# Summing the squares of the hidden tiles: GpSimd's accumulating DMAs and TensorE in place of VectorE

## The chip, the cores and the metric

One Trainium2 chip, all 8 of its cores. Each core has one of the eight sequences (512 tokens of 512 channels) and all weights, and no core talks to another. The metric is the device time of the slowest core in microseconds, median over the runs.

## The reference

All of it is one block: an attention-like part (WKV scan) with a layer norm and modulation, then a feed-forward part. The change lies in the feed-forward part:

```python
wq_gu = ternary_quant(w_gate_up)            # groups of 64: scale = mean |w|, w -> round(w / scale) clipped, times scale
gu = jnp.einsum('bsd,hd->bsh', x, wq_gu)
gate, up = jnp.split(gu, 2, axis=-1)
h = jax.nn.silu(gate) * up                  # 512 tokens x 2048
hn = rms_norm(h)                            # h * rsqrt(mean(h * h) + eps), over the 2048
return jnp.einsum('bsh,dh->bsd', hn, ternary_quant(w_proj))
...
x = x + gb * _L0_ffn_ref(h, ...)
```

The kernel multiplies the unnormalised h by the projection and scales the result by the root afterwards, so it needs the sum of squares of h for each token only at the end.

## The kernel before

The program of each engine is written out by hand, with semaphores between them. The first 106 us are layer norm, the modulation vectors, key, value and receptance products, the scan and the output projection of the attention part. The rest is the feed-forward part.

**The hidden loop.** h has 2048 columns, worked as NJ = 16 tiles j of 128 (partitions) by 512 tokens. In iteration j TensorE computes the two products of tile j (`up_tile(2j)` the gate, `up_tile(2j+1)` the up half, 8 matmuls each, since h2 is held as a high and a low part), then the projection of tile j-2 (`down_tile`, 8 matmuls). In between stand up to three `mean_of_groups`, small products that give the group scales of weight pieces quantized for later tiles. Three units of 512 columns are quantized per iteration ("pieces"; a block has two).

- ScalarE in iteration j: SiLU of the gate half into `sg` (L827), copies of group means (L637), absolute value and sign of raw weights (L622, L625), then the rounded high part of tile j-1 (`split_hid`, L805) and its square (`square`, L811) into the two-deep ring `hid_sq`; tile 0's goes straight into `ssq`.
- VectorE: the product `hid` (L1110), the quantization of one or two blocks (six instructions each: L904, L909, L913, L919, L926, L932), the low part of tile j-1 (`split_hid_lo`, L1088), and `add_squares(j-1)` (L1095), which adds `hid_sq` to `ssq`. Iterations 10 and 12 have two modulation sums more each (L884).
- GpSimd: one DMA for each quantized block, which widens it from bf16 into the weight tiles `wq_gu` (six deep) or `wq_proj` (`widen`, L1179). It waits for VectorE's sign product of that block. `q_abs`, the source, is a ring of five: ScalarE's absolute value of block q waits until the widening of block q-5 has landed.
- SyncE: the raw weights, one load of 512 KB per block into a ring of three (L340).

**The end.** After the loop TensorE broadcasts the gate row gb into bank 7 (L395), does the projections of tiles 14 and 15 for the first 128 tokens, and then sums `ssq` over its partitions: 4 products with a column of ones (L610), one per 128 tokens. Then come the other three output tiles (`down_tile`, L500). VectorE turns the sum into the mean (`ms`, L1151), GpSimd takes the power -1/2 (`inv`, L1256), and VectorE (output tiles 0 and 3) or ScalarE and GpSimd (1 and 2, L853, L1259) scale and add the residual; SyncE stores each tile of 256 KB.

`wv` is a buffer of the scan stage (128 x 512 f32), free in the hidden loop; `num_done` counts the scans that read it.

Of the kernel before, what the change touches and what calls it, by code (L numbers as in the profile page):

```python
# [9 lines left out]
ALU = mybir.AluOpType  # L10
# [3 lines left out]
P = 128  # L14
# [3 lines left out]
KD = D // P  # L18
TT = T // P
HALF = T // 2  # L20
GROUP = 64
NJ = HID // P
# [33 lines left out]
N_BLOCKS = len(BLOCKS)  # L56
# [4 lines left out]
LATE_BLOCKS = range(3, ATTN_BLOCKS)  # L61
# [24 lines left out]
MEAN_BANK = 7  # L86
# [9 lines left out]
def attn_ffn_block(nc, x, c_row, wmod_t, w_kvr, w_o, blocks, decay_in, first_in, out):  # L96
# [4 lines left out]
    with ExitStack() as ctx:  # L101
        def sem(name):
            return ctx.enter_context(nc.semaphore(name))

        def keep(name, shape, dt, stack=ctx):
            return stack.enter_context(nc.sbuf_tensor(name, shape, dt))

        bank = [ctx.enter_context(nc.psum_tensor(f"bank{n}", [P, PIECE], F32)) for n in range(8)]
# [34 lines left out]
        hid = keep("hid", [P, 2, T], F32)  # L143
        hid_sq = keep("hid_sq", [P, 2, T], F32)
        ssq = keep("ssq", [P, T], F32)
# [5 lines left out]
        wv = keep("wv", [P, T], F32)  # L151
# [9 lines left out]
        ones = keep("ones", [P, P], F32)  # L161
# [68 lines left out]
        num_done = sem("num_done")  # L230
# [28 lines left out]
        hi_ready = sem("hi_ready")  # L259
        lo_ready = sem("lo_ready")  # L260
        sq_ready = sem("sq_ready")
        ssq_ready = sem("ssq_ready")
        down_done = sem("down_done")
        ssq_filled = sem("ssq_filled")
        ms_ready = sem("ms_ready")
# [32 lines left out]
        def beside(j, first, count):  # L298

            return range(min(first + PIECES * max(j - 1, 0), count), min(first + PIECES * j, count))  # L300

        def pieces_beside(j):
            return beside(j, 2 * ATTN_BLOCKS, 2 * N_BLOCKS)
# [5 lines left out]
        def columns_2_bank(n, k):  # L309

            return bank[T2_BANKS[n][k // 2]][:, (k % 2) * HALF:(k % 2 + 1) * HALF]

        def half_of(rows, k, n):

            return rows[:, k, n * HALF:(n + 1) * HALF]
# [65 lines left out]
        def _(pe):  # L381
# [116 lines left out]
            def down_tile(j, t):  # L498
                for part in range(2):
                    mm = nc.tensor.matmul(bank[t][:], hid_s[:, j % RING_HID, part, t * P:(t + 1) * P],  # L500
                                          wq_proj[:, j // 2, j % 2, :],
                                          start=(j == 0 and part == 0), stop=(j == NJ - 1 and part == 1))
                return mm

            def wait_down(j):
                wait_wq(pe, POSITION["proj", j // 2])
                pe.wait_ge(lo_ready, j + 1)

            def hold_clock(count, into):

                for _ in range(count):
                    nc.tensor.matmul(bank[into][:, 0:P], group_mean[:], group_mean[:], start=True, stop=True)
# [3 lines left out]
            for t in range(TT):  # L516
                pe.wait_ge(xn_ready, t + 1)
                for k in range(KD):
                    mm = nc.tensor.transpose(bank[T1_BANKS[k]][:, t * P:(t + 1) * P], xn1[:, t, k * P:(k + 1) * P], ident[:])
# [52 lines left out]
            for j in range(NJ):  # L572
# [11 lines left out]
                if j >= 2:  # L584
                    wait_down(j - 2)
                    for t in range(TT):
                        mm = down_tile(j - 2, t)
# [12 lines left out]
            for t in range(TT):  # L600
                down_tile(NJ - 2, t)
                if t == 0:
                    wait_down(NJ - 1)
                down_tile(NJ - 1, t).then_inc(out_filled, 1)
                if t == 0:

                    pe.wait_ge(bcast_read, 2)
                    pe.wait_ge(ssq_ready, NJ - 1)
                    for s in range(TT):
                        mm = nc.tensor.matmul(bank[MEAN_BANK][:, s:s + 1], ssq[:, s * P:(s + 1) * P], ones[:, 0:1],  # L610
                                              start=True, stop=True)
                    mm.then_inc(ssq_filled, 1)

        @block.scalar
        def _(act):
# [188 lines left out]
                nc.scalar.activation(hid_s[:, j % RING_HID, 0, :], hid[:, j % 2, :], ACT.Copy).then_inc(hi_ready, 1)  # L805

            def square(j):
                if j >= 3:

                    act.wait_ge(ssq_ready, j - 2)  # L810
                nc.scalar.activation(ssq[:] if j == 0 else hid_sq[:, j % 2, :], hid[:, j % 2, :],  # L811
                                     ACT.Square).then_inc(sq_ready, 1)

            def weight_step(u):
# [42 lines left out]
        def _(dve):  # L857
# [63 lines left out]
            def mask(q):  # L921

                a = q_abs[:, q % RING_Q, :]
                dve.wait_ge(mask_ready, q + 1)
                dve.wait_ge(value_ready, q + 1)
                nc.vector.tensor_tensor(a, a, q_mask[:], ALU.mult).then_inc(masked, 1)  # L926
# [8 lines left out]
            def begin(q):  # L935
                clamp_scale(q)
                mask(q - 1)
# [150 lines left out]
                nc.vector.tensor_tensor(hid_s[:, j % RING_HID, 1, :], hid[:, j % 2, :],  # L1088
                                        hid_s[:, j % RING_HID, 0, :].bitcast(F32), ALU.subtract).then_inc(lo_ready, 1)

            def add_squares(j):
                dve.wait_ge(sq_ready, j + 1)
                if j > 1:
                    dve.wait_ge(ssq_ready, j - 1)
                nc.vector.tensor_tensor(ssq[:], ssq[:], hid_sq[:, j % 2, :], ALU.add).then_inc(ssq_ready, 1)  # L1095

            for j in range(NJ):
                late = LATE_BLOCKS[j:j + 1]
                for q in late:
                    begin(q)  # L1100
                if j == NJ - 2:
                    mask(N_BLOCKS - 1)
                    signed(N_BLOCKS - 1)
                dve.wait_ge(up_filled, 2 * j + 2)
                dve.wait_ge(silu_ready, j + 1)
                if j >= 2:

                    dve.wait_ge(lo_ready, j - 1)
                    dve.wait_ge(sq_ready, j - 1)
                nc.vector.tensor_tensor(hid[:, j % 2, :], bank[UP_BANKS[(2 * j + 1) % 3]][:], sg[:, j % 2, :],  # L1110
                                        ALU.mult).then_inc(hid_ready, 1)
                for q in late:
                    finish(q)
                whole = [p // 2 for p in pieces_beside(j) if p % 2]
                for q in whole[:1]:
                    begin(q)
                    finish(q)
                if j > 0:
                    split_hid_lo(j - 1)
                if j > 1:  # L1120
                    add_squares(j - 1)
                for q in whole[1:]:
                    begin(q)
                    finish(q)
                for n in GB_BESIDE.get(j, ()):
                    modulation(n)
                if j == NJ - 2:
                    dve.wait_ge(mod_done, GA[-1] + 1 + len(VECTOR_CB) + KD)
                    clamp(1, GB)

            split_hid_lo(NJ - 1)
            add_squares(NJ - 1)

            def scale_out(t):
# [22 lines left out]
        def _(pool):  # L1159
# [16 lines left out]
            def widen(q):  # L1176
                dst = quantized_place(pool, q)
                pool.wait_ge(signed_ready, q + 1)
                nc.gpsimd.dma_start(dst, q_abs[:, q % RING_Q, :]).then_inc(wq_landed[q % RING_Q], 16)  # L1179
# [70 lines left out]
                    nc.gpsimd.tensor_tensor(half_of(h2[:, 1], k, n), column, half_of(h2[:, 0], k, n).bitcast(F32),  # L1250
                                            ALU.subtract).then_inc(h2_lo_ready, 1)

            for q in range(1, N_BLOCKS):
                widen(q)
            pool.wait_ge(ms_ready, 1)
            nc.gpsimd.tensor_tensor(inv[:], ms[:], minus_half[:], ALU.pow).then_inc(inv_ready, 1)  # L1256
            for n, t in enumerate(POOL_OUT):
# [37 lines left out]
```

## Time and profile before

| | |
|---|---|
| median of 2 runs | 238.15 us (237.2 to 239.11) |
| profiled execution, time | 238.25 us |
| profiled execution, span of the slowest core (core 2) | 236.5 us |
| spans of the 8 cores | 232.0 to 236.5 us |
| TensorE busy, core 2 | 194.4 us (82%) |
| VectorE busy | 204.9 us (87%) |
| ScalarE busy | 138.9 us (59%) |
| GpSimd busy | 76.5 us (32%) |
| mean granted clock of TensorE, core 2 | 0.795 |

The profile is of one execution, and its page is of the slowest core; the span is the time from the first to the last instruction, so it is a little less than the run's time. Busy shares are means over stages with different limits. A matmul's end is modelled, and neighbours in a row overlap, so sums of their durations exceed the time from the first to the last. In the chain of work that ended last the pieces don't overlap.

### The profile page before, as it was taken

What the parts mean: (1) busy time and instruction counts of PE and PEld (TensorE: products, weight loads), DVE (VectorE), ACT (ScalarE), POOL (GpSimd) and SP (SyncE); (2) the same over time, 40 slices, a digit from 0 to 9 for tenths busy, and PEclk for the clock granted to TensorE, in tenths of its full rate; (3) what the DMA queues carried; (4) which work ended last, traced back from release to release, by engine and by line L of the source; (5) the groups of instructions that cost most, each with busy time, mean ns of one, the idle gap of its engine ahead of it and who ended that gap; (6) DMA issues with size and microseconds to landing.
All of it is one profiled execution on the core that took longest, in us unless ns stands there. A gap on an engine that the chain in (4) does not pass through costs nothing.

```text
span 236.5 us, 2751 instructions; the slowest of 8 cores (232.0 to 236.5 us)
## 1 busy us (share of the span) xinstructions
PE 194.4 (82%) x864; PEld 150.8 (64%) x864; DVE 204.9 (87%) x314; ACT 138.9 (59%) x223; POOL 76.5 (32%) x72
## 2 busy tenths in 40 slices
PE   7419999159951983998496999999999999998991
PEld 7419787047841762787374777777777777776880
DVE  3369999999999998868929997999999999999673
ACT  2015766077670535485375788898888898842431
POOL 1123987049970990148101000010001000010014
PEclk9955999959875686688668688888888888888998
DMA  6999999702201070220346397475957755234304
GB/s 155 154 335 273 328 333 329 270 1 91 89 12 78 0 266 3 89 89 0 129 115 230 104 252 240 161 252 143 336 177 226 238 150 188 89 107 143 105 3 179
DMA packets 12782, 38.19 MB, mean 162 GB/s; under 512 B 1504, under 2 KB 1504, under 8 KB 12640
## 3 DMA queue, kind: packets, MB, share of 16 engines
q1 hardware_dynamic: 9312, 25.44, 36.2%
q0 software_dynamic: 3456, 12.58, 15.7%
q8 instruction: 7, 0.11, 0.2%
q14 instruction: 7, 0.06, 0.1%
HBM read 24.38 MB, written 1.05 MB: 108 GB/s over the span
## 4 chain that ended last, share of the span: by engine, by line
DVE 43%; PE 39%; DMA 6%; issue 6%; POOL 2%; ACT 1%; SPq 1%; POOLq 1%; DVEq 0%; ACTq 0%
PE bank L476 19%; PE bank L500 10%; DVE den L1008 6%; DMA wmod_sb<-in_wmod_t 5%; DVE wmod_sb L884 5%; DVE num L1014 4%; DVE q_scale L909 4%; PE bank L388 3%; DVE q_mask L913 3%; DVE q_abs L919 3%; DVE den L997 3%; DVE kw L992 2%; PE bank L451 2%; DVE q_abs L932 2%; DVE q_scale L904 2%
## 5 line engine op out<-in xcount | busy, mean ns | idle before, releaser
L476 PE MATMUL bank<-h,wq_gu 128*128 128x512 f32 x240 | 72.3, 459 | 3.0 <-DMA wq_gu<-q_abs 3.0
L476 PEld LDWEIGHTS bank<-h,wq_gu 128*128 128x128 f32 x240 | 54.1, 226 | 14.0 <-DMA wq_gu<-q_abs 3.3
L500 PE MATMUL bank<-wq_proj,hid_s 128*128 128x512 f32 x128 | 41.7, 469 | 3.4 <-DVE hid_s L1088 3.4
L637 ACT ACTIVATE q_scale<-bank 128x512 bf16<-128x512 f32 x48 | 28.5, 593 | 15.9 <-PE bank L388 15.9
L500 PEld LDWEIGHTS bank<-wq_proj,hid_s 128*128 128x128 f32 x128 | 27.3, 217 | 8.6 <-DMA wq_proj<-q_abs 2.5
L1179 POOL DMA_DIRECT2D wq_gu<-q_abs x16 | 8.8, 550 | 60.9 <-DVE q_abs L932 50.6
L622 ACT ACTIVATE q_abs<-raw 128x1024 bf16<-128x1024 f32 x24 | 25.3, 1054 | 5.0 <-DMA wq_proj<-q_abs 2.7
L625 ACT ACTIVATE q_sign<-raw 128x1024 bf16<-128x1024 f32 x24 | 25.3, 1053 | 0.0
L451 PE MATMUL bank<-wo_hi,rw 128*128 128x512 f32 x32 | 14.7, 553 | 12.0 <-issue 7.5
L388 PE MATMUL bank<-q_abs,group_mean 128*128 128x512 bf16 x48 | 21.6, 450 | 0.0
L827 ACT ACTIVATE sg<-bank 128x512 f32<-128x512 f32 x16 | 9.6, 599 | 19.2 <-PE bank L476 17.1
L444 PE MATMUL bank<-h,kvr_hi 128*128 128x512 f32 x72 | 20.8, 429 | 0.0
L884 DVE CUSTOM_DVE_ANT_0 wmod_sb<-wmod_sb,c_silu 128x512 f32<-128x512 f32 x18 | 17.1, 988 | 3.8 <-DMA wmod_sb<-in_wmod_t 3.8
L1110 DVE TENSOR_TENSOR hid<-bank,sg 128x512 f32<-128x512 f32 x16 | 11.0, 686 | 9.8 <-PE bank L476 9.6
L932 DVE TENSOR_TENSOR q_abs<-q_abs,q_sign 128x1024 bf16<-128x1024 bf16 x24 | 17.9, 745 | 0.1
L926 DVE TENSOR_TENSOR q_abs<-q_abs,q_mask 128x1024 bf16<-128x1024 bf16 x24 | 17.8, 744 | 0.1
L1173 POOL TENSOR_TENSOR kvr_lo<-kvr_raw,kvr_hi 128x512 fp32r<-128x512 f32 (+2 forms) x6 | 15.4, 2569 | 7.9 <-ACT kvr_hi L643 7.9
L909 DVE TENSOR_TENSOR q_scale<-q_scale,q_abs 128x1024 bf16<-128x1024 bf16 x24 | 17.9, 744 | 0.0
L451 PEld LDWEIGHTS bank<-wo_hi,rw 128*128 128x128 f32 x32 | 8.5, 272 | 14.7 <-issue 12.9
L919 DVE TENSOR_TENSOR q_abs<-q_abs,q_scale 128x1024 bf16<-128x1024 bf16 x24 | 17.5, 728 | 0.0
L913 DVE TENSOR_TENSOR q_mask<-q_scale,q_abs 128x1024 bf16<-128x1024 bf16 x24 | 17.3, 722 | 0.0
L444 PEld LDWEIGHTS bank<-h,kvr_hi 128*128 128x128 f32 x72 | 14.8, 208 | 2.9
(101 smaller groups left out, 335.1 us busy)
## 6 DMA issues: line engine op xcount, KB each, us to landing
raw<-in_blocks SPq DMA_DIRECT2D x24, 512.0 KB, 3.8
wq_gu<-q_abs POOLq DMA_DIRECT2D x16, 512.0 KB, 4.1
wmod_sb<-in_wmod_t SPq DMA_DIRECT2D x12, 512.0 KB, 8.6
wq_proj<-q_abs POOLq DMA_DIRECT2D x8, 512.0 KB, 3.5
kvr_raw<-in_w_kvr SPq DMA_DIRECT2D x2, 768.0 KB, 9.6
xs<-in_x SPq DMA_DIRECT2D x4, 256.0 KB, 4.5
kvr_raw<-in_w_kvr SPq DMA_DIRECT2D x2, 512.0 KB, 8.2
wo_raw<-in_w_o SPq DMA_DIRECT2D x1, 1024.0 KB, 14.8
```

The costliest lines, as they stand in the source:

```text
L388: nc.tensor.matmul(bank[MEAN_BANK][:], group_mean[:], q_abs[:, q % RING_Q, piece * PIECE:(piece + 1) * PIECE], start=True, stop=True).then ...
L444: mm = nc.tensor.matmul(into[:], (kvr_hi, kvr_lo)[wp][:, c, w, k, :], h[:, hp, k, :], start=first_one, stop=last_one)
L451: mm = nc.tensor.matmul(bank[Y_BANKS[t]][:], rw[:, rp, c, t * P:(t + 1) * P], (wo_hi, wo_lo)[op][:, c, :], start=(c == 0 and rp == 0 and o ...
L476: mm = nc.tensor.matmul(bank[UP_BANKS[n % 3]][:], wq_gu[:, gu_place(j), k, g, :], h2[:, part, k, :], start=(part == 0 and k == 0), stop=(p ...
L500: mm = nc.tensor.matmul(bank[t][:], hid_s[:, j % RING_HID, part, t * P:(t + 1) * P], wq_proj[:, j // 2, j % 2, :], start=(j == 0 and part ...
L622: nc.scalar.activation(q_abs[:, q % RING_Q, :], raw[:, q % RING_RAW], ACT.Abs).then_inc(abs_ready, 1)
L625: nc.scalar.activation(q_sign[:, q % RING_Q, :], raw[:, q % RING_RAW], ACT.Sign).then_inc(sign_ready, 1)
L637: nc.scalar.activation(q_scale[:, q % RING_SCALE, piece * PIECE:(piece + 1) * PIECE], bank[MEAN_BANK][:], ACT.Copy).then_inc(mean_read, 1)
L884: nc.vector.tensor_tensor_reduce(w, w, c_silu[:], 1.0, start, ALU.mult, ALU.add, mod[:, n:n + 1]).then_inc(mod_done, 1)
L909: nc.vector.tensor_tensor(s, s, q_abs[:, q % RING_Q, :], ALU.subtract).then_inc(rest_ready, 1)
L913: nc.vector.tensor_tensor(q_mask[:], q_scale[:, q % RING_SCALE, :], q_abs[:, q % RING_Q, :], ALU.is_lt).then_inc(mask_ready, 1)
L919: nc.vector.tensor_tensor(a, a, q_scale[:, q % RING_SCALE, :], ALU.add).then_inc(value_ready, 1)
```

## The change

`add_squares` leaves VectorE. Now GpSimd issues one accumulating DMA for each of the tiles 2 to 14, after the widenings of its iteration. There are two accumulators, `ssq` for even tiles and `wv` for odd ones, which ScalarE fills directly with the squares of tiles 0 and 1. The square of tile 15 is not added; TensorE sums all three (`wv`, `ssq`, `hid_sq` of tile 15) over the partitions into the same four columns, 12 products where 4 were. The semaphore `ssq_ready` is replaced by one for each accumulator. The order of GpSimd's widenings is written out in the loop over j, so that the additions can stand between them.

```diff
+        def sq_sum(j):
+            return (ssq, wv)[j % 2][:]
...
+            def sum_tokens(squares, start, stop):
+                for s in range(TT):
+                    mm = nc.tensor.matmul(bank[MEAN_BANK][:, s:s + 1], squares[:, s * P:(s + 1) * P], ones[:, 0:1],
+                                          start=start and s == 0, stop=stop and s == TT - 1)
+                return mm
...
                     pe.wait_ge(bcast_read, 2)
-                    pe.wait_ge(ssq_ready, NJ - 1)
-                    for s in range(TT):
-                        mm = nc.tensor.matmul(bank[MEAN_BANK][:, s:s + 1], ssq[:, s * P:(s + 1) * P], ones[:, 0:1],
-                                              start=True, stop=True)
-                    mm.then_inc(ssq_filled, 1)
+                    pe.wait_ge(sq_added[1], (NJ // 2 - 2) * 16)
+                    sum_tokens(sq_sum(1), True, False)
+                    pe.wait_ge(sq_added[0], (NJ // 2 - 1) * 16)
+                    sum_tokens(sq_sum(0), False, False)
+                    pe.wait_ge(sq_ready, NJ)
+                    sum_tokens(hid_sq[:, (NJ - 1) % 2, :], False, True).then_inc(ssq_filled, 1)
...
             def square(j):
-                if j >= 3:
-
-                    act.wait_ge(ssq_ready, j - 2)
-                nc.scalar.activation(ssq[:] if j == 0 else hid_sq[:, j % 2, :], hid[:, j % 2, :],
+                if j == 1:
+
+                    act.wait_ge(num_done, KD)
+                if j >= 4:
+
+                    act.wait_ge(sq_added[j % 2], (j // 2 - 1) * 16)
+                nc.scalar.activation(sq_sum(j) if j < 2 else hid_sq[:, j % 2, :], hid[:, j % 2, :],
                                      ACT.Square).then_inc(sq_ready, 1)
...
-            def add_squares(j):
-                dve.wait_ge(sq_ready, j + 1)
-                if j > 1:
-                    dve.wait_ge(ssq_ready, j - 1)
-                nc.vector.tensor_tensor(ssq[:], ssq[:], hid_sq[:, j % 2, :], ALU.add).then_inc(ssq_ready, 1)
...
-                if j > 1:
-                    add_squares(j - 1)
...
-            add_squares(NJ - 1)
...
-            for q in range(1, N_BLOCKS):
+            def add_squares(j):
+
+                pool.wait_ge(sq_ready, j + 1)
+                if j >= 4:
+                    pool.wait_ge(sq_added[j % 2], (j // 2 - 1) * 16)
+                nc.gpsimd.dma_start(sq_sum(j), hid_sq[:, j % 2, :], accum_op=ALU.add).then_inc(sq_added[j % 2], 16)
+
+            for q in range(1, LATE_BLOCKS[0] - 1):
                 widen(q)
+            for j in range(NJ):
+                for q in LATE_BLOCKS[j:j + 1]:
+                    widen(q - 1)
+                if j == NJ - 2:
+                    widen(N_BLOCKS - 1)
+                for q in [p // 2 for p in pieces_beside(j) if p % 2]:
+                    widen(q - 1)
+                if j > 2:
+                    add_squares(j - 1)
```

## Rows read from the trace of the kernel before

**Rows 1.** The cores: span, mean granted clock.
```profile
core 2: 236.5 us, clock 0.795
core 4: 235.3 us, clock 0.807
```

**Rows 2.** Core 2's stretches: length, busy us by engine, PEclk, DMA share, GB/s.
```profile
136.00:200.00 64.00, 64.00 (x244) 47.62 (x243) 60.63 (x109) 54.29 (x81) 6.89 (x13) 0.81 0.72 218
200.00:212.00 12.00, 12.00 (x46) 8.71 (x45) 12.00 (x22) 7.73 (x14) 1.56 (x3) 0.81 0.26 87
112.00:118.00 6.00, 3.01 (x9) 1.84 (x9) 6.00 (x12) 2.14 (x3) 1.15 (x2) 0.65 0.32 109
218.00:224.00 6.00, 5.92 (x25) 4.95 (x26) 4.20 (x10) 1.79 (x4) 0.53 (x1) 0.96 0.46 156
224.00:229.50 5.50, 5.50 (x33) 4.73 (x33) 3.95 (x8) 2.66 (x7) 0.78 (x1) 1.00 0.01 3
```

**Rows 3.** The chain that ended last, in order of time: start, us, what.
```profile
155.64 2.10 PE bank L476 x8
...
162.78 2.10 PE bank L476 x8
...
223.99 1.81 PE bank L500 x8
...
227.62 0.81 PE bank L610 x8
```

**Rows 4.** Additions and squares: ns min/median/max, first and last start.
```profile
L1095 DVE TENSOR_TENSOR ssq<-ssq,hid_sq x15: 679/682/685, 134.9 to 226.4; 128x512 f32<-128x512 f32 x15
L811 ACT ACTIVATE hid_sq<-hid x15: 618/622/626, 131.5 to 225.4; 128x512 f32<-128x512 f32 x15
```

**Rows 5.** Core 2's timeline, all engines: start, us, what, idle before.
```profile
157.75 0.53 POOL L1179 DMA_DIRECT2D wq_gu<-q_abs  x1 [3.41 <-PE bank L476]
162.61 2.27 PE L476 MATMUL bank<-h,wq_gu 128*128 128x512 f32 x8
202.99 0.68 DVE L1095 TENSOR_TENSOR ssq<-ssq,hid_sq 128x512 f32<-128x512 f32 x1
203.59 0.68 DVE L1110 TENSOR_TENSOR hid<-bank,sg 128x512 f32<-128x512 f32 x1
208.13 0.68 DVE L1095 TENSOR_TENSOR ssq<-ssq,hid_sq 128x512 f32<-128x512 f32 x1
218.08 2.26 PE L500 MATMUL bank<-wq_proj,hid_s 128*128 128x512 f32 x8 [1.17 <-DVE hid_s L1088]
223.23 0.62 ACT L811 ACTIVATE hid_sq<-hid 128x512 f32<-128x512 f32 x1
227.46 0.98 PE L610 MATMUL bank<-ones,ssq 128*128 128x1 f32 x8
```

**Rows 6.** DMA from 136 to 200 us; landing times of widenings; the page's output stores.
```profile
q1 hardware_dynamic: 1809, 6.56, 37.7%
q0 software_dynamic: 2016, 7.34, 33.8%
DMA to landing us min/median/max: 2.9/4.6/5.5
out<-xs SPq DMA_DIRECT2D x4, 256.0 KB, 2.1
```

**Rows 7.** Stretches of core 4 (two), core 6, core 0; core 4's TensorE timeline.
```profile
180.00:184.00 4.00, 4.00 (x17) 2.91 (x16) 4.00 (x8) 3.53 (x7) 0.58 (x2) 0.81 0.74 253
186.00:200.00 14.00, 13.07 (x56) 9.03 (x55) 13.86 (x27) 12.66 (x21) 1.59 (x3) 1.00 0.52 168
...
186.00:200.00 14.00, 14.00 (x53) 10.19 (x53) 14.00 (x27) 11.82 (x19) 1.59 (x3) 0.81 0.48 150
...
218.00:220.00 2.00, 2.00 (x10) 1.60 (x9) 1.90 (x7) 0.00 (x0) 0.53 (x1) 0.98 0.46 162
...
215.51 1.84 PE L500 MATMUL bank<-wq_proj,hid_s 128*128 128x512 f32 x6 [2.95 <-DVE hid_s L1088]
```

More of the change, by code:

```diff
@@ L261, in attn_ffn_block @@
         sq_ready = sem("sq_ready")
-        ssq_ready = sem("ssq_ready")
+        sq_added = [sem(f"sq_added{i}") for i in range(2)]
         down_done = sem("down_done")
```

## The prediction, made before the changed kernel was run

> **What bounds the kernel now.** I read the cores first, then stretches, then TensorE's own timeline, then who is late where TensorE pauses.
>
> The time of a run is that of the slowest core. In the profiled execution that is core 2, 236.5 us from first to last instruction, 1.2 us behind the next, and the run took 238.25 us, 1.75 us more than the span [rows 1]. The median of the runs shown, 238.15 us, is 0.1 us below that execution, so I add up on the span of core 2 and put 1.65 us on top.
>
> The changed lines work in the stage that computes the hidden tiles, 114 to 231 us. From 136 to 200 us TensorE is busy for all 64.00 us and VectorE for 60.63 [rows 2]. TensorE has the longer queue there: one of its iterations starts at 155.64 and the next at 162.78 [rows 3], 7.14 us for 24 matmuls of weights and up to three of group means, with no idle time in between. VectorE's fifteen additions of squares take 682 ns each [rows 4], 10.2 us of VectorE's busy time (9, since neighbours overlap: an addition at 202.99 and the product after it at 203.59 start 0.6 us apart [rows 5]), but from 136 to 200 us they delay nobody: TensorE never waits. From 200 us on VectorE is busy without a break (12.00 of 12.00) and it falls behind, since iterations 12 and 14 also carry two modulation sums each [rows 2]. In the chain that ended last VectorE is therefore the engine up to 218 us, and TensorE holds it from there to its last matmuls [rows 3]. TensorE's timeline gives the price of that: it stands still for 1.17 us before 218.08, waiting for the split of a hidden tile on VectorE, and for nothing else between 136 us and there [rows 2, 5]. The earlier waits (TensorE is busy for 3.01 of 6 us from 112 us on [rows 2]) lie before the first addition of squares at 134.9 us [rows 4], and the change doesn't reach them.
>
> So the 10 us that leave VectorE stand against one wait of 1.17 us. On core 2 everything else of them is slack.
>
> **The change, part by part.**
>
> *VectorE's additions go away.* Fifteen instructions at 0.68 us [rows 4], at 0.6 us from one start to the next. Cover: TensorE's 7.14 us an iteration. What comes back is the wait of 1.17 us: two additions, at 202.99 and 208.13 us [rows 5], lie on VectorE between the last product that TensorE didn't wait for and the late split, 1.2 us in all, so they cover it. Behind it, next late is TensorE itself, whose queue is then full from 136 us to the end. Term: -1.2 us.
>
> *The last sum grows from 4 products to 12.* Today 4 products with one column each are 8 pieces (f32 goes in two), 0.81 us of the chain [rows 3], about 0.10 us a piece at a granted clock of 1.00. The change makes it three accumulators or tiles, 24 pieces, 2.43 us. This sits between the first output tile and the other three [rows 5], so all of the increase lies on the path: 16 pieces by 0.101 us, +1.6 us. Nothing hides it: the pieces are in TensorE's order ahead of twelve matmuls that the last output tiles need, and the reciprocal root, which ScalarE and GpSimd wait for, hangs on them too. The bounds are +0.8 (if a piece in a longer row took half of that) and +1.9 (if the clock is 0.81 there, a factor 1.16, below).
>
> *ScalarE's squares* stay the same number, at 622 ns [rows 4]; only the targets differ. The wait of square(1) is for something done before the stage. Square(j) waits for the transfer of tile j-2 instead of an addition; two iterations are 14 us, longer than any transfer of this stage takes to land (5.5 us at most [rows 6]). Cost nothing unless a transfer takes over 10 us.
>
> *GpSimd issues 13 accumulating transfers* (tiles 2 to 14). The trace has none of that kind, so its price needs bounds. An issue of a widening transfer costs GpSimd 0.53 us; 13 are 7 us on an engine busy 6.89 of 64 us [rows 2, 5]: covered. For the 16 DMA engines: the 12 raw loads and 13 to 14 widenings take 37.7% and 33.8% of 64 us between 136 and 200 us, so 0.72 of the engines' time [rows 2, 6]. A widening (14 in 21.6 us) is 1.54 us of all 16 engines for 0.26 MB read and 0.52 MB written, a raw load (6.56 MB in 24.1 us) 3.7 us per MB. An accumulate of 0.26 MB reads source and target and writes the target. Lower bound: 0.26 MB at the loads' rate, 0.97 us. Upper bound: two widenings, 3.1 us. I take 1.6 us, since the bytes in and out, 0.79 MB, are the same as a widening's. About 9.5 of them fall between 136 and 200 us, 15 us, which lifts 46.1 busy us to 61 of 64: share 0.95. That is just not full.
>
> The Trainium skill (Collectives: The Full Stack, "The bandwidth ceiling: the fold count and why AG ≠ RS ≠ AR") holds that an add in a DMA costs no time of its own and only the second source read, which doubles the read side. By that rule one accumulate would be an estimated two reads of 0.26 MB at the loads' rate, 1.9 us, and the share 1.00: more than my 0.95 and at the edge of the slower rival. No row here shows an add, so both stand.
>
> *What queues behind them.* GpSimd's queue also issues the widened weights. Order: in each iteration first the widenings, then the addition, so an addition waits for VectorE's sign product ahead of it, and its own wait (square(j), which ScalarE made before VectorE could start the next iteration) keeps no widening back. On the DMA rings an addition follows a widening. The tight place is here: the widening issued at 157.75 is needed by TensorE at 162.61, 4.86 us on, and its kind lands after 2.9 to 5.5 us, median 4.6 [rows 5, 6]. So the weights arrive just in time every second iteration. VectorE without one addition per iteration issues it 0.6 us sooner; the extra traffic makes it land later, from 0 (it is ahead of the add) to 1.6 us (a full add in its way). Net between 0 and +1.0 us for each of about five such places; those nearest are the landing times already seen beside a raw load, which fit, so I take +0.3 in sum and keep +3 for the range.
>
> *The tail.* The addition of tile 14 can start when ScalarE has squared it, 223.85 us [rows 5]; issue 0.53; TensorE wants it after the first 8 of the 24 pieces, 228.27 us. The lead is 4.4 us, or the same after the shift of all by 1.2 us. A widening lands in 2.9 us at least and 5.5 at most, the stores of 256 KB at the end in 2.1 [rows 6], and the DMA engines are at 0.01 in that stretch [rows 2]. I take 3.5 us and no wait; bounds 0 and +1.1 us.
>
> Sum: -1.2 + 1.6 + 0.3 + 0 = +0.7 us: span 237.2, and with 1.65 on top a time of 238.8 us. The gain of the removed wait is paid back by the longer sum.
>
> **Rivals.**
>
> 1. *The clock stays low at the end.* TensorE's granted clock is 0.81 from 136 us, and is 0.96 from 218 to 224 us and 1.00 after that on core 2; core 0 has 0.98 from 218 to 220 us [rows 2, 7]. What core 2's TensorE did before it rose: it had just stood still for 1.17 us [rows 5]. With the change it doesn't. If it was this pause that brought the clock back, the tail is run at 0.81: 8 matmuls take 2.10 us there against 1.81 at 1.00 [rows 3], a factor 1.16 on about 10 us: +1.6 us, time 240.4. Against it: core 4 had 1.00 from 186 to 200 us after 4.00 busy us of 4 at 0.81 [rows 7], so without a pause, and the pause of 3 us near 114 us ended at 0.65 [rows 2], not at 1.00. By that rule the low clock would hold to the end with no pauses, which is this rival's 240.4.
>
> 2. *The DMA engines become the bound, slower.* Place: iterations 3 to 11, 136 to 200 us. Free are 64 - 46.1 = 17.9 us for 9.5 adds, so it decides from 1.9 us per add. At 3.1 us the demand is 75.5 us, 11 us too much; the lead of raw loads and the last third of the stage (share 0.26) take back perhaps 5. +6 us: 244.8. For it: within these 64 us the engines are full in bursts (0.72 in the mean leaves the rest idle only between them). Against it: the bytes.
>
> 3. *Faster: the slowest core is one with the clock back early.* Core 4 at 1.00 is bound by VectorE: it waits 2.95 us at a stretch near 215 us, and is busy 13.07 of 14 us before [rows 7]. There the removed additions are worth 0.9 + 3.0 = 4 us. If the slowest core is of that sort, -4 +1.6 gives 235.8; core 2, the slowest, is not.
>
> 4. *The change doesn't do what it says*: the accumulates land so late that squares, or the last sum, wait for them (over 10 us each, or over 4.4 for the last). About +3, 241.8.
>
> **How the numbers follow.** Forecast 238.8 at 0.47; clock held 240.4 at 0.25; DMA bound 244.8 at 0.11; faster 235.8 at 0.09; late adds 241.8 at 0.08. The range takes in the clock rival, the late adds and the +3 of the just-in-time weights, and below the cheap sum with a little of rival 3: 236.4 to 242.6. A measurement of this kernel can tell about 2%, 4.8 us, from no change: faster than 233.4 needs more than rival 3 gives, 0.04; slower than 242.9 is rival 2, 0.12; within 0.84.
>
> **What would show it.** TensorE's wait for the split near 217 us gone, VectorE's busy time 10 us less, iterations still 7.14 us; 24 pieces of the last sum in 2.4 us; DMA share 0.9 to 0.97 between 136 and 200 us; clock 1.00 or 0.81 after 218 us for rival 1. I am wrong if TensorE waits in the middle of the stage, for weights or for q_abs, or if the slowest core's iterations are shorter than 7.1 us.

## Result: 1.5% slower, more than the forecast and inside its range

The changed kernel takes 241.07 us (median of 11 runs) and the kernel before 237.15 (10 runs on the same chip). The ratio is 1.0146, with a 95% interval of 1.0106 to 1.0187, so the change costs +3.5 us. In some executions the cores of one die have a lower clock, or the whole run is over 1.5% longer; every ratio in this document compares only the other executions, so it differs a little from the quotient of the medians. The forecast was +0.7 us. It had the sign and held the time in its range, but it missed most of the size.

The profiled execution of the changed kernel took 240.19 us. Its slowest core is now core 0. The first two rows are spans and mean granted clocks. The next are stretches of core 0, with the columns of [rows 2], and then one stretch of core 7.

```profile
core 0: 238.4 us, clock 0.789
core 7: 237.8 us, clock 0.805
```

```profile
136.00:200.00 64.00, 63.88 (x237) 47.13 (x241) 55.49 (x100) 53.99 (x81) 14.94 (x21) 0.81 0.89 247
200.00:212.00 12.00, 12.00 (x46) 8.97 (x46) 11.26 (x21) 7.93 (x14) 3.40 (x5) 0.81 0.43 128
218.00:224.00 6.00, 6.00 (x28) 4.93 (x27) 3.13 (x9) 2.81 (x8) 2.30 (x3) 0.97 0.75 175
224.00:229.50 5.50, 5.50 (x42) 5.05 (x41) 1.84 (x4) 1.63 (x3) 0.02 (x2) 1.00 0.28 48
230.00:233.00 3.00, 3.00 (x10) 2.31 (x8) 2.04 (x3) 1.04 (x2) 1.65 (x2) 0.53 0.17 62
...
230.00:233.00 3.00, 1.71 (x8) 1.07 (x6) 2.88 (x5) 1.45 (x2) 1.65 (x3) 1.00 0.24 90
```

The first two rows answer to the first two of [rows 2]. VectorE is less busy (55.5 us of 64 instead of 60.6), TensorE is as full as before at the same 0.81, and the DMA share has risen from 0.72 to 0.89 (the rows of before are of core 2; core 0 itself had 60.4 us and 0.67). The fifth row has no counterpart before the change. TensorE is busy for the whole stretch, but its granted clock is 0.53, while core 7 has 1.00 at that time. The chain that ended last (start, us, what) and TensorE's timeline on core 0 (with the idle time before a piece in brackets) show what it costs.

```profile
156.63 5.71 DMA wq_gu<-q_abs
...
222.97 1.81 PE bank L504 x8
...
226.59 2.60 PE bank L516 x24
229.20 4.45 PE bank L504 x12
```

```profile
216.99 2.31 PE L504 MATMUL bank<-wq_proj,hid_s 128*128 128x512 f32 x8 [0.22 <-DVE hid_s L1103]
...
227.27 1.03 PE L516 MATMUL bank<-ones,ssq 128*128 128x1 f32 x8
```

The wait for the split is down to 0.22 us, from 1.17 in [rows 5]. So it is on six cores; on cores 2 and 3, whose clock was 1.00 from 185 us on, a wait of 2.0 us is left. The sum over the partitions is 24 pieces in 2.60 us where it was 8 in 0.81 [rows 3]. Behind it the 12 matmuls of the last three output tiles take 4.45 us. Before the change they took 2.97 to 3.03 us on all 8 cores. After it they take 4.35 to 5.47 us on cores 0 to 5, and 3.02 on cores 6 and 7, whose clock stayed at 1.00. On cores 1 and 4 the clock fell before the row had ended: its last eight pieces took 1.20 and 1.46 us where they take 1.03 on the others. The row of `ssq` follows that of `wv` without idle time, so the last addition had landed when it was wanted.

In the loop the price lies on other cores than the slowest. On core 3 TensorE stood still twice for weights.

```profile
160.66 2.39 PE L480 MATMUL bank<-h,wq_gu 128*128 128x512 f32 x8 [1.28 <-DMA wq_gu<-q_abs]
...
190.68 2.12 PE L480 MATMUL bank<-h,wq_gu 128*128 128x512 f32 x8 [1.71 <-DMA wq_gu<-q_abs]
```

Summed from 136 to 225 us, TensorE's waits for widened weights were 0 on five of the eight cores before (0.40, 0.41 and 0.22 us on cores 3 to 5) and are 0, 0.66, 0.99, 2.99, 0.89, 0.50, 0.84 and 1.16 us after. The DMA rows for core 0 follow: the queues from 136 to 200 us (packets, MB, share of 16 engines), then the issues of one accumulator on GpSimd (ns min/median/max, first and last start) with their landing times.

```profile
q0 software_dynamic: 3162, 9.41, 51.8%
q1 hardware_dynamic: 1745, 6.32, 36.7%
```

```profile
L1264 POOL DMA_DIRECT2D ssq<-hid_sq x7: 874/904/941, 142.2 to 223.1; - x7
DMA to landing us min/median/max: 3.3/5.6/7.2
```

GpSimd's queue holds the engines for 51.8% of that time, where it was 33.8% [rows 6]. Over the whole span the page gives it 23.5% of 238.4 us now; before it was this row:

```profile
q0 software_dynamic: 3456, 12.58, 15.7%
```

That is 56.0 us against 37.1 us, and 18.9 us by 13 additions makes 1.45 us of all 16 engines each.

### The profile page after: what moved, and what is told of

Same layout as the page of the kernel before. It is cut to its first block, busy times and chain, and to the rows that moved or that the text cites. A ratio compares the mean times of both kernels' runs of the same rounds, so it can differ in the third digit from the quotient of the medians.

```text
span 238.4 us, 2768 instructions; the slowest of 8 cores (234.8 to 238.4 us)
## 1 busy us (share of the span) xinstructions
PE 197.7 (83%) x870; PEld 153.7 (64%) x880; DVE 196.6 (82%) x299; ACT 139.0 (58%) x223; POOL 88.9 (37%) x85
## 3 DMA queue, kind: packets, MB, share of 16 engines
q0 software_dynamic: 5328, 15.99, 23.5%
HBM read 24.38 MB, written 1.05 MB: 107 GB/s over the span
## 4 chain that ended last, share of the span: by engine, by line
DVE 42%; PE 39%; DMA 8%; issue 5%; POOL 1%; ACT 1%; SPq 1%; DVEq 0%; POOLq 0%
PE bank L480 19%; PE bank L504 11%; DVE den L1023 6%; DMA wmod_sb<-in_wmod_t 4%; DVE wmod_sb L899 4%; DMA wq_gu<-q_abs 4%; DVE num L1029 4%; DVE q_scale L924 3%; DVE q_abs L947 3%; DVE q_mask L928 3%; DVE den L1012 3%; PE bank L392 2%; DVE q_abs L934 2%; DVE kw L1007 2%; PE bank L455 2%
## 5 line engine op out<-in xcount | busy, mean ns | idle before, releaser
L504 PE MATMUL bank<-wq_proj,hid_s 128*128 128x512 f32 x128 | 43.6, 487 | 2.4 <-DVE hid_s L1103 2.4
L504 PEld LDWEIGHTS bank<-wq_proj,hid_s 128*128 128x128 f32 x128 | 28.6, 226 | 7.7 <-issue 3.2
L448 PE MATMUL bank<-h,kvr_hi 128*128 128x512 f32 x72 | 21.3, 437 | 0.0
L842 ACT ACTIVATE sg<-bank 128x512 f32<-128x512 f32 x16 | 9.6, 598 | 18.9 <-PE bank L480 16.7
L448 PEld LDWEIGHTS bank<-h,kvr_hi 128*128 128x128 f32 x72 | 15.3, 215 | 3.1
L392 PE MATMUL bank<-q_abs,group_mean 128*128 128x512 bf16 x38 | 17.3, 454 | 0.0
```

The source lines that it names most:

```text
L448: mm = nc.tensor.matmul(into[:], (kvr_hi, kvr_lo)[wp][:, c, w, k, :], h[:, hp, k, :], start=first_one, stop=last_one)
```

## Experiments

They ran on three other chips (1 to 4 on one, 5 to 8 on the second, 9 to 12 on the third), on which the kernel before takes 234.0 to 234.6 us and TensorE mostly has a granted clock of 1.00 in the loop (mean 0.90 over the span, where the first chip has 0.80). All ratios are therefore to the kernel before on the same chip. On these chips "late weights" means the sum of TensorE's waits for widenings from 136 to 225 us in one profile, as the median of its 8 cores; "the last twelve" are the matmuls of the last three output tiles.

**1. The change with the short sum.** Only `ssq` is summed; the odd tiles and tile 15 are left out of the sum.

```diff
-                    sum_tokens(sq_sum(1), True, False)
...
-                    sum_tokens(sq_sum(0), False, False)
...
-                    sum_tokens(hid_sq[:, (NJ - 1) % 2, :], False, True).then_inc(ssq_filled, 1)
+                    sum_tokens(sq_sum(0), True, True).then_inc(ssq_filled, 1)
```

> The changed kernel, but TensorE sums only the even accumulator over the partitions: 4 products (8 pieces) where the change has 12 (24 pieces). The odd accumulator and the square of tile 15 are left out of the sum. All transfers and waits stay. Theory 1 (the tail: 24 pieces in a row cost 1.8 us more than 8, and after them TensorE's clock falls to 0.50, which costs about 1.4 us more in the last 12 matmuls; the transfers cost little): the last sum takes 0.8 us, the clock stays at 1.00 to the end, time within 0.5 us of the kernel before, ratio 0.998 to 1.003. Theory 2 (the accumulating transfers hold up the widened weights, the tail costs only its 1.6 us): ratio about 1.008.

Measured: 1.0051 (1.0015 to 1.0087), between the two theories. The last twelve take 3.0 us on all 8 cores, and late weights are 3.5 us. So the transfers cost something that the removed additions don't give back, and the longer sum is not the whole.

**2. The kernel before with the long sum.** `ssq` is summed three times and the mean is divided by three.

```diff
+                    for n in range(3):
+                        for s in range(TT):
+                            mm = nc.tensor.matmul(bank[MEAN_BANK][:, s:s + 1], ssq[:, s * P:(s + 1) * P], ones[:, 0:1],
+                                                  start=n == 0 and s == 0, stop=n == 2 and s == TT - 1)
```

> The kernel before, but its last sum goes three times over the one accumulator (24 pieces) with the mean divided by three: VectorE still adds, there are no accumulating transfers. Theory 1: +1.8 us for the pieces and up to +1.4 us for a clock of 0.50 behind them, ratio 1.010 to 1.014. Theory 2: +1.6 us only, ratio 1.007.

Measured: 1.0179 (1.0115 to 1.0243), from four executions that lie 3 us apart. The profile is of the longest of all six, 241.12 us, so only its tail is read here. The chain of its slowest core ends in this way:

```profile
226.68 2.62 PE bank L611 x24
229.29 4.46 PE bank L500 x12
```

The last twelve take 4.2 to 4.6 us on all 8 cores. Nothing but the row of one-column products was touched, so the fall of the clock belongs to it and not to the transfers or to VectorE's relief.

**3. The change without its transfers.** Tiles 2 to 14 are left out of the sum, and the waits for their transfers go too; the 24 pieces stay.

```diff
-                if j > 2:
-                    add_squares(j - 1)
```

> The changed kernel without its 13 accumulating transfers (the squares of tiles 2 to 14 are left out of the sum); 24 pieces in the last sum as in the change. Theory 1: the wait of 1.17 us near 217 us goes, the tail costs 1.8 + 1.4, ratio 1.006 to 1.010, and the waits for widened weights near 160 and 190 us shrink to those of the kernel before (0.4 us at most). Theory 2: ratio 1.000 to 1.003, as the transfers were the cost.

Measured: 1.0032 (0.9995 to 1.0069), late weights 2.1 us, and the slow last twelve on 6 of 8 cores. The clock fell as theory 1 says, but the time is at the upper edge of theory 2.

**4. VectorE merges the accumulators.** The transfers add tiles 2 to 13; VectorE adds `wv` and the last two tiles at the end; the sum is short again.

```diff
+            nc.vector.tensor_tensor(ssq[:], ssq[:], wv[:], ALU.add).then_inc(merged, 1)
...
+            for n, j in enumerate((NJ - 2, NJ - 1)):
+                nc.vector.tensor_tensor(ssq[:], ssq[:], hid_sq[:, j % 2, :], ALU.add).then_inc(merged, 1)
```

> The changed kernel, but GpSimd's transfers add only tiles 2 to 13, and VectorE, which waits in the tail anyway, adds the odd accumulator, tile 14 and tile 15 into the even one; TensorE sums 4 products. It computes the whole result. Theory 1: wait near 217 us 0.2 instead of 1.17, three additions in the tail for two before (+0.3 us), widened weights 0.5 to 1 us late, clock 1.00 to the end: ratio 0.998 to 1.004. Theory 2: ratio about 1.008.

Measured: 1.0026 (0.9996 to 1.0055). The last twelve take 3.0 us everywhere, TensorE waits 0.45 us for the merged sum, and late weights are 2.7 us.

**5. The change again,** unedited, on such a chip.

> The changed kernel itself, on the chip of this call, as the line that the next three are compared with. Theory 1 (tail 1.8 us of pieces and about 1.5 us of a clock of 0.50 after them, transfers up to 2 us through late weights, VectorE's relief -1 us where the clock is 0.81 and about -3 us where it is 1.00): ratio 1.015 to 1.020 at either clock. Theory 2 (only the pieces and the transfers, no clock): 1.008 to 1.012.

Measured: 1.0129 (1.0085 to 1.0173), the same as on the first chip within the intervals. Late weights are 3.5 us, and the last twelve are slow on 7 of 8 cores. The clock fell, but theory 1's 1.015 to 1.020 was too high for the time.

**6. One third of the sum ahead.** The pieces of `wv` go in front of the broadcast of gb, 16 stay in a row at the old place. All sums go to bank 6.

```diff
+            pe.wait_ge(hid_ready, NJ - 1)
+            pe.wait_ge(sq_added[1], (NJ // 2 - 2) * 16)
+            sum_tokens(sq_sum(1), True, False)
```

> The changed kernel with the same 24 pieces, but the 8 of the odd accumulator stand ahead of the gate's broadcast, in a bank that is free there; after the first output tile come 16 in a row. Result complete. Theory 1: the clock falls because of the long row of products with one column, so with the row cut to 16 it stays at 1.00 in the last 12 matmuls (3.0 us, not 4.5): 1.5 us less than the change, ratio 1.009 to 1.013. Theory 2 (the row has nothing to do with the clock): as the change.

Measured: 1.0075 (1.0040 to 1.0111). The number of pieces is that of the change, but the last twelve take 2.97 to 3.02 us on all 8 cores. Both kernels on core 0 from 226 to 228 us, the change (experiment 5) first:

```profile
226.00:228.00 2.00, 2.00 (x7) 1.56 (x6) 1.11 (x2) 0.33 (x1) 0.94 (x1) 0.56 0.00 0
```

```profile
226.00:228.00 2.00, 2.00 (x10) 1.68 (x10) 1.04 (x3) 0.09 (x1) 1.04 (x1) 1.00 0.00 0
```

```profile
224.35 1.71 PE bank L516 x16
226.06 1.04 PE bank L504 x4
```

The last fence is this kernel's chain: 16 pieces in a row, and four matmuls in 1.04 us behind them. TensorE is busy in all of both stretches, at 0.56 in the one and 1.00 in the other. So it is pieces in an unbroken row that bring the fall. The time differs from that of experiment 5 by 0.54% with an uncertainty of 0.57, so the traces show the fall gone and the times don't yet show its price.

**7. The relief alone.** No additions at all, on no engine, and the short sum; all squares but tile 0's are left out.

> VectorE's relief alone: no additions on VectorE, no accumulating transfers, 4 products in the last sum; the squares of all tiles but 0 are left out of the sum. Theory 1: ratio 0.995 where the granted clock is 0.81 (wait of 1.17 us gone), 0.987 to 0.990 where it is 1.00. Theory 3 (VectorE's additions never cost anything): 1.000.

Measured: 0.9924 (0.9898 to 0.9951), or -1.8 us. This is what VectorE's fifteen additions cost, less than the 1.0 to 1.3% expected at this clock. One wait of 2.0 us for the split remains even then, and late weights are 2.1 us without any transfer. In experiment 2, whose loop is that of the kernel before, they are 1.5 us, and TensorE's waits for the split 4.4 us: at this clock weights and splits were both late before the change too.

**8. Few transfers.** VectorE adds as before up to tile 8. Tile 9's square is made directly in `wv`; tiles 10, 11 and 12 go by transfer; VectorE adds 13, `wv`, 14 and 15. The sum is short.

```diff
+                if j - 1 in (10, 12):
...
+                    nc.gpsimd.dma_start(ssq[:], hid_sq[:, 0, :], accum_op=ALU.add).then_inc(to_ssq, 16)
+                if j - 1 == 11:
...
+                    nc.gpsimd.dma_start(wv[:], hid_sq[:, 1, :], accum_op=ALU.add).then_inc(to_wv, 16)
```

> A version meant to keep the relief and drop the costs, result complete: VectorE adds as before up to tile 8; tile 9's square goes from ScalarE straight into the second accumulator; only tiles 10, 11, 12 are added by transfers (three, after most raw loads are over); VectorE adds tile 13, the second accumulator, tiles 14 and 15; TensorE sums 4 products. Theory 1: four additions fewer on VectorE where it falls behind, no clock fall, hardly a late weight: ratio 0.990 to 0.997, below the kernel before. Theory 2 (any accumulating transfer holds up the weights): 1.000 to 1.005.

Measured: 0.9933 (0.9900 to 0.9965), the whole result computed, faster than both kernels. Late weights are 0.8 us. VectorE makes 12 additions instead of 15, and the transfers start near 193, 202 and 207 us (core 0), the last two where raw loads have become few (DMA share 0.26 from 200 us on [rows 2]). Not all of the relief is kept: TensorE still waits 4.5 us for splits in the median, from 152 us on, where it is 2.3 us in experiment 7.

**9. The transfers alone.** The kernel before, with 13 accumulating transfers into a spare tile beside VectorE's own additions.

```diff
+                    nc.gpsimd.dma_start(wv[:], hid_sq[:, (j - 1) % 2, :], accum_op=ALU.add).then_inc(sq_copied, 16)
...
+            pool.wait_ge(sq_copied, 16 * (NJ - 3))
```

> The kernel before with the change's 13 accumulating transfers added to it, of tiles 2 to 14, all into one spare accumulator that nobody reads; VectorE still adds, the last sum has 4 products. So the price of the transfers alone. Theory 1 (they cost by making widened weights late, 1 to 3 us): ratio 1.004 to 1.013, waits for widened weights at least 1 us a core longer than in the kernel before, landing times up by about 0.3 to 1 us. Theory 3 (they are free, the loss is all tail): 1.000.

Measured: 1.0105 (1.0065 to 1.0146). These are core 0's waits of TensorE (us in total, times, longest) from 136 to 225 us, the landing times of its widenings into `wq_gu` in that time, and its stretch of 54 us, first here and then in experiment 7:

```profile
PE bank L477 <- DMA wq_gu<-q_abs: 6.2, 4, 3.9
PE bank L501 <- DVE hid_s L1093: 2.8, 2, 2.6
...
DMA to landing us min/median/max: 2.9/5.0/7.6
...
136.00:190.00 54.00, 47.62 (x198) 33.61 (x201) 53.37 (x95) 46.00 (x69) 12.89 (x18) 1.00 0.92 263
```

```profile
PE bank L480 <- DMA wq_gu<-q_abs: 2.3, 4, 0.9
PE bank L504 <- DVE hid_s L1096: 2.0, 1, 2.0
...
DMA to landing us min/median/max: 2.8/4.9/5.4
...
136.00:190.00 54.00, 51.53 (x220) 36.61 (x218) 50.35 (x89) 48.81 (x74) 6.36 (x12) 1.00 0.77 234
```

With the transfers the DMA share is 0.92 instead of 0.77, four waits for weights take 6.2 us instead of 2.3, and TensorE is busy for 3.9 us less of the same 54 (part of which is VectorE's additions, which experiment 7 doesn't have). Core 0 is the worst of the eight here. The median core against that of experiment 2, which has VectorE's additions and the loop of the kernel before, is fairer: late weights of 3.3 us against 1.5, landings of 4.6 us against 3.8 in the median and of 5.8 against 5.3 at most. The share is below 1, but the weights are late: what counts is how long one widening takes to land, not whether the engines have room in the mean. GpSimd's own queue isn't the cause: from 136 to 215 us every widening found GpSimd idle, on all cores of experiments 1, 5 and 9 and of the changed kernel on the first chip. But the 1.05% is not the late weights alone. The last edited line lets the reciprocal root wait for the last transfer, which the change doesn't do, and VectorE waited 0.4 to 2.2 us for the root on seven cores.

**10. Plain copies.** The change, with transfers that copy instead of adding, so that tiles are lost from the sum.

```diff
-                nc.gpsimd.dma_start(sq_sum(j), hid_sq[:, j % 2, :], accum_op=ALU.add).then_inc(sq_added[j % 2], 16)
+                nc.gpsimd.dma_start(sq_sum(j), hid_sq[:, j % 2, :]).then_inc(sq_added[j % 2], 16)
```

> The changed kernel, its 13 transfers plain copies of the same 256 KB (the accumulator keeps the last square only; the rest of the sum is left out). Theory 1a (the bytes and descriptors of any transfer on that queue are the cost): as the change, ratio about 1.013. Theory 1b (the read of the accumulator in the add is the cost): 1.003 to 1.008, GpSimd's issue back from 0.9 to 0.53 us, the DMA share of the middle of the stage down by 0.05 or more from 0.90.

Measured: 1.0105 (1.0052 to 1.0159), not told apart from the change itself (experiment 5), so the time doesn't say whether cheaper transfers would help. The prices did fall as theory 1b says: the DMA share from 136 to 190 us is 0.80 to 0.86 on the eight cores, where it is 0.90 to 0.97 in experiment 5. First the queue over the span of 234.9 us and GpSimd's issues (busy us, mean ns) here, then the issues in the changed kernel:

```profile
q0 software_dynamic: 4496, 15.99, 19.6%
...
L1264 POOL DMA_DIRECT2D ssq<-hid_sq x7 | 3.8, 543 | 4.7 <-ACT hid_sq L826 4.7
```

```profile
L1264 POOL DMA_DIRECT2D ssq<-hid_sq x7 | 6.3, 905 | 3.0 <-ACT hid_sq L826 3.0
```

A copy costs (46.0 - 37.1) / 13 = 0.69 us of the 16 engines and an addition of the same 256 KB 1.47 us (experiment 5: 23.9% of 235.0 us, by the same working), 2.1 times as much. The latter is issued in 0.91 us and the former in 0.54. Late weights with copies are 3.1 us, against 3.5.

**11. Another way at the wait.** The kernel before; only the split of tile 12 goes ahead of the quantized block in iteration 13.

```diff
+                if j == NJ - 3:
+                    split_hid_lo(j - 1)
...
-                if j > 0:
+                if j > 0 and j != NJ - 3:
```

> The kernel before, all additions on VectorE; only VectorE's order is changed in one iteration, 13, where the split of tile 12 goes ahead of the block of weights instead of behind it. Theory 1 (the one wait near 217 us is the order's, not the additions'): the wait of 1.17 us (2 to 3 us at a clock of 1.00) goes, ratio 0.988 to 0.995, as much as the relief gave. Theory 3 (VectorE is behind anyhow and the wait only moves): 0.998 to 1.000.

Measured: 1.0044 (1.0012 to 1.0076), slower. Neither theory had that. TensorE's waits for splits shrank to 1.9 us in the median (4.4 in experiment 2), but late weights rose to 5.2 us (1.5 there). Core 0's timeline shows the longest such wait at the next tile; the stretch behind it follows.

```profile
212.96 4.38 PE L476 MATMUL bank<-h,wq_gu 128*128 128x512 f32 x11 [3.23 <-DMA wq_gu<-q_abs]
...
213.00:217.00 4.00, 4.00 (x11) 3.20 (x12) 2.03 (x7) 0.32 (x1) 0.53 (x1) 0.57 0.40 135
```

The block that now comes after the split is the last one, and its widened weights are 3.23 us late. The clock is 0.57 behind that pause.

**12. Experiments 8 and 11 together.**

> The version with three transfers (tiles 10 to 12) and 4 products, and the split of tile 12 ahead of the block in iteration 13. Theory 1: the gains add where the clock is 1.00 (that version still waits 2.04 us there), ratio 0.983 to 0.989. Theory 3: as that version, 0.993.

Measured: 0.9989 (0.9958 to 1.0020), which neither theory had. It is 0.56% (± 0.45) worse than experiment 8 on its chip, with late weights of 4.1 us where 8 has 0.8. The order of VectorE's work in iteration 13 is better as it was.

## Why the forecast was right in sign and wrong in size

**The profiles of the first chip.** I split each core's time behind TensorE's first projection of the hidden loop (near 127 us) at that of tile 12, the last but one of the loop (near 217 us). On the median core the first stretch went from 87.96 to 88.03 us and the second from 18.82 to 21.61 us. The forecast had -0.9 us for the first and +1.6 us for the second. In the first the removed wait (0.95 us on the median core) is paid back by weights that came late (0.86 us, none on the slowest core). So in these two profiles the end of the kernel is the term that was missed by most. By its own sign the forecast was also wrong in the middle of the stage: "I am wrong if TensorE waits in the middle of the stage, for weights" is what seven of the eight cores did (three had such waits before, of 0.4 us at most).

**What the parts cost on the other chips.** By the times of the runs the change comes apart like this:

| part | from | % | us |
|---|---|---|---|
| VectorE's additions gone | experiment 7 | -0.76 ± 0.26 | -1.8 |
| longer sum, clock behind it included | 3 less 7 | +1.08 ± 0.46 | +2.5 |
| thirteen transfers | 1 less 7 | +1.27 ± 0.45 | +3.0 |
| sum | | +1.59 ± 0.58 | +3.7 |
| the change | experiment 5 | +1.29 ± 0.44 | +3.0 |

Experiments 1 and 3 ran on one chip and 5 and 7 on another. Two experiments give a part in another way: experiment 2 has +1.79 ± 0.64 for the longer sum, and experiment 9 has +1.05 ± 0.41 for the transfers, with a wait that the change doesn't have. So each part is known to about 0.5%, or 1 us, and not better.

**The removed wait, -1.2 us.** On the first chip it went from 1.17 to 0.22 us, so 0.2 us of the term was missing. At a clock of 1.00 the relief is worth 1.8 us. The step held. (Its text puts the modulation sums into iterations 12 and 14; they run in 10 and 12, at 197.2 and 212.1 us on core 2, which leaves the term as it is.)

**The longer sum, +1.6 us.** The 16 added pieces cost 2.60 - 0.81 = +1.79 us (0.108 us for each of the 24), inside the bounds of 0.8 to 1.9. What the step left out is the engine's clock *behind* the row: the last twelve matmuls took about 1.5 us more on the slowest core. The bound for a lower clock (a factor 1.16) was meant for 0.81, not for the 0.50 that came. Not all of it reaches the end: on core 0 the second of these stretches grew from 18.76 to 21.41 us, 2.65 us. I read this as the reciprocal root, scaling and stores being partly beside these matmuls; no run separates it. So this term was mis-sized by about 1 us.

**Just-in-time weights, +0.3 us.** On the other chips this is the step that failed by most; on the first chip late weights are 0.9 us on the median core. The place was named, and +3 was kept for the range, but I took the transfers to fit beside it because the nearest landings did. Transfers alone cost +1.27% (1 less 7), 3.0 us. Part of that lies in which core is the slowest. The median core's first stretch was 81.6 and 81.9 us without transfers (experiments 3 and 7) and 82.2 to 83.9 us with twelve or thirteen additions (1, 4, 5 and 6). In the chain of the changed kernel the widening at 156.63 us takes 5.71 us, where the kernel before had it wanted 4.86 us after its issue [rows 5]. The prices of the engines were close: 1.45 us an addition where I took 1.6, a share of 0.89 where I had 0.95. The error was to go on from "the share is just not full" to "the weights arrive", although those weights had no lead.

Here a page of the Trainium skill (Collectives: The Full Stack, "The bandwidth ceiling: the fold count and why AG ≠ RS ≠ AR") stands beside a number: an add is slower for its second source read and not for the adding. By that rule an addition should read twice what a copy does, and experiment 10 has 1.47 against 0.69 us, so these traces agree. The 1.9 us estimated from it, at the rate of the raw loads, was too high.

**The last addition, 0 us.** Right: the last addition, issued before 224 us, had landed by 227.27.

**Rival 1, the clock held at 0.81.** Its reason is refuted. Core 0 had 0.97 from 218 to 224 us with a pause of only 0.22 us ahead, and 1.00 after that. On six cores of either kernel the clock rose between 217.5 and 219.4 us, whether the pause had been 1.2 or 0.2 us long and whether it had ended 1 us before or 5 us (core 4 after the change: 212.8 us). The chance of 0.25 was given to a low clock in the tail for the wrong cause: it came, deeper (0.50) and later, behind the row of small products. That the rival's 240.4 us lies near the measured 241.07 is luck, and so in part is the range: it held the time by terms kept for other causes. The Trainium skill's limiter (TensorE: Matmul & The Clock Gate, "Seeing it yourself"), taken as holding the whole die to the end, isn't what this trace shows either: cores 2 and 3 had 1.00 from 185 us on, while cores 0 and 1 of their die had 0.81 up to 218.6 us, and then these two rose as well, with TensorE busy.

**Rival 2, the DMA engines full:** not reached, at 1.45 us an addition and a deciding point of 1.9. **Rival 3, faster:** its relief is real, 1.8 us, and it showed as soon as it was not paid back (experiments 7 and 8). **Rival 4, late additions:** the longest landing was 7.2 us on core 0, under the 10 us at which squares would wait.

**What stays open.** On the first chip the median core's time from the first projection of the loop (near 127 us) to the end grew by 2.6 us (106.81 to 109.41), and the slowest core's time over many runs by 3.5. The remaining 0.9 us would be in how the slowest of eight falls, with waits for weights that differ from core to core; one profile of each kernel can't show it. Nor was the price of each part measured on that chip, at a loop clock of 0.81. That a transfer of half the price would save time wasn't shown (experiment 10). And why the clock falls behind 24 pieces in most cores and behind 16 in none is not known; no row of a length between was run.

## What to carry to other kernels

Before work moves to a queue that also brings just-in-time data, compare the lead of that data with its landing time, and not the mean share of the DMA engines: in experiment 1 weights were 3.5 us late at shares of 0.90 to 0.95. Move only as much work as the late data can bear: with the short sum, three transfers gained 0.7% (experiment 8) and thirteen lost 0.5% (experiment 1). And look at the clock behind a long row of tiny matmuls, not only at the row's own duration; splitting the row removed the fall.

## What the hardware showed that I had not expected

- **Clock behind one-column products.** In the five kernels with 24 such pieces in an unbroken row (2.60 us), the last twelve matmuls were slow on 33 of 40 cores, with 4.2 to 5.5 us instead of 3.0 and a granted clock of 0.50 on the way, which is the 1.2 GHz level, though TensorE had not been idle. In the nine kernels with 8 or 16 in a row it was 0 of 72.
- **Clock in the loop.** The kernel before had a mean clock of 0.80 in its profile on one chip and mostly 0.90 in its runs on three others, and cores of one die differed, in pairs: cores 4 and 5 rose to 1.00 near 185 us before the change and cores 2 and 3 after it. Some executions on the first chip had pairs with a mean of 0.90 too.
- **Accumulating transfers.** One of 256 KB within SBUF takes 1.47 us of the 16 engines, twice a plain copy's 0.69; it landed after 3.3 to 7.2 us (core 0 of the changed kernel); GpSimd spends 0.9 to 1.0 us on issuing it, where a copy takes 0.54.
